# Condition of a transformer layer summed on TensorE between the turns of x, and h of tile 1 rounded before a table load

**Trace summary.** The page is one execution under the profiler, slowest core; times in us unless marked ns, Lnnn a source line. Parts: engine busy times, 40 slices in busy tenths (PEclk is TensorE's granted clock), DMA queues, the critical chain, the costliest instruction groups (busy, mean ns, idle before and its releaser), DMA issues. The chain is left out here.

```text
span 294.5 us, 5485 instructions; the slowest of 8 cores (289.3 to 294.5 us)
## 1 busy us (share of the span) xinstructions
PE 270.6 (92%) x2046; PEld 205.3 (70%) x2046; DVE 207.9 (71%) x475; ACT 156.0 (53%) x318; POOL 100.5 (34%) x109
## 2 busy tenths in 40 slices
PE   7978999989799999698889978999999998999893
PEld 7967877766577677364657677888888877787431
DVE  3774656476758757998889944798784699566693
ACT  2753757486657775676667635546564122313413
POOL 1280400899995443330331110000000006382760
PEclk9998799999799999999999999999999999999999
DMA  7999996394929529280300005964408100110103
GB/s 144 310 298 313 375 324 243 118 226 166 253 100 294 201 98 303 111 288 9 136 2 0 4 0 108 309 228 145 141 2 280 43 0 0 37 40 0 37 0 142
DMA packets 14185, 42.90 MB, mean 146 GB/s; under 512 B 1336, under 2 KB 1860, under 8 KB 11984
## 3 DMA queue, kind: packets, MB, share of 16 engines
q1 hardware_dynamic: 14160, 42.57, 45.1%
HBM read 41.49 MB, written 1.05 MB: 144 GB/s over the span
## 5 line engine op out<-in xcount | busy, mean ns | idle before, releaser
L697 ACT ACTIVATE at_probs<-at_probs,at_neg_max 128x512 f32<-128x512 f32 x64 | 46.0, 720 | 28.6 <-DVE at_neg_max L551 28.3
L1044 PE MATMUL shared<-h_hi,weights 128*128 128x512 f32 (+1 forms) x152 | 42.1, 361 | 3.6 <-DVE h_lo L623 2.3
L889 PE MATMUL at_ps_p<-padded,at_probs 128*128 128x128 f32 x256 | 35.7, 278 | 7.7 <-DVE at_probs_t L561 6.9
L889 PEld LDWEIGHTS at_ps_p<-padded,at_probs 128*128 128x128 f32 x256 | 30.5, 143 | 17.4 <-ACT at_probs L697 7.3
L1543 PE MATMUL ff_acc<-weights,ff_act_hi 128*128 128x512 f32 x128 | 42.1, 409 | 0.0
L398 POOL TENSOR_TENSOR at_probs<-at_probs,at_masked_add 128x512 f32<-128x512 f32 x28 | 32.5, 1187 | 26.4 <-DMA at_probs<-in_fside_Bx16xSxS 26.4
L551 DVE CUSTOM_DVE_ANT_0 at_probs<-shared,at_probs 128x512 f32<-128x512 f32 x48 | 31.5, 686 | 12.0 <-PE shared L872 5.2
L1044 PEld LDWEIGHTS shared<-h_hi,weights 128*128 128x128 f32 x152 | 27.1, 188 | 8.5 <-issue 3.9
L834 PE MATMUL at_ps_m<-weights 128*128 128x512 f32 x108 | 29.9, 419 | 1.4 <-ACT weights L754 1.4
L707 ACT COPY at_probs_t<-at_ps_p 128x512 f32<-128x512 f32 x47 | 26.2, 578 | 6.1 <-PE at_ps_p L889 6.1
L1193 POOL TENSOR_TENSOR rstd<-moments,eps 128x1 f32<-128x1 f32 x4 | 0.8, 190 | 81.1 <-DVE moments L1322 81.1
(11 more groups left out here) (243 smaller groups left out, 554.9 us busy)
## 6 DMA issues: line engine op xcount, KB each, us to landing
at_probs<-in_fside_Bx16xSxS SPq DMA_DIRECT2D x16, 1024.0 KB, 7.3
raw<-in_L_cond_W SPq DMA_DIRECT2D x4, 1024.0 KB, 7.7
at_w_ada<-in_L_cond_W_ada SPq DMA_DIRECT2D x4, 512.0 KB, 10.1
at_raw_b<-in_L_cond_W SPq DMA_DIRECT2D x2, 1024.0 KB, 8.7
ff_raw<-in_L_cond_W SPq DMA_DIRECT2D x2, 1024.0 KB, 6.6
at_probs<-in_x SPq DMA_DIRECT2D x2, 512.0 KB, 7.9
at_probs_t<-in_L_cond_Wv SPq DMA_DIRECT2D x1, 1024.0 KB, 17.5
at_wo<-in_L_cond_Wo SPq DMA_DIRECT2D x1, 1024.0 KB, 11.3
```

The lines of the kernel that those rows point to most:

```text
L697: nc.scalar.activation(tile_of(s, head), tile_of(s, head), ACT.Exp, scale=-1.0, bias=neg_max[s % 2][:, head:head + 1], accum_out=sums[s % ...
L889: last = nc.tensor.transpose(ps_p[u % 2][:, t * P:(t + 1) * P], tile_of(s, head)[:, t * P:(t + 1) * P], ident[:, :])
L1044: last = nc.tensor.matmul(shared.banks[i % SCORE_BANKS][:, tokens], lhs, rhs, start=(k == 0 and tokens.start == 0), stop=(k == len(pairs) ...
```

**Old kernel.**

| what | value |
|---|---|
| median of three runs | 296.68 us |
| the profiled execution, and the span of its slowest core | 296.23 us, 294.5 us |
| spans of the eight cores | 289.3 to 294.5 us |
| busy: TensorE, VectorE, ScalarE, GpSimd | 92%, 71%, 53%, 34% |
| a pass of 128x128 in the warm-up (line 943), 58 of them in a row | 6.64 us |
| two float32 passes of 512 columns in a row (line 834, at_wo) | 1.02 us |
| x of tile 3 normalised by ScalarE (line 747) | 21.19 to 22.00 us |
| DMA share of the stretch from 22 to 26 us | 1.08 |
| first scores (line 872) | 37.80 us |

**Task.**

```python
emb = silu(sin_emb(timestep)) @ W_ada + b_ada          # W_ada is 512 x 1024
scale, shift = split(emb)
x = layernorm(src) * (1.0 + scale) + shift             # src is the rotated x, 512 x 512 per core
q, k, v = x @ Wq + bq, x @ Wk + bk, x @ Wv + bv        # 16 heads of 32
probs = softmax(q k^T / sqrt(32) + attention_bias, masked)
x = x + (probs @ v) @ Wo + bo
h = layernorm(x) * g2 + beta2
x = x + gelu2(h @ W1 + b1) @ W2 + b2
```

**Patch.** The sums of the condition are made by TensorE: silu, repeated over 32 columns, is the stationary operand and W_ada the moving one, accumulated over the four row tiles in two banks. The products stand between the turns of x. VectorE and ScalarE copy 32 equal rows of the sums to SBUF, and eight turns of 32 rows bring them into columns. The loads of W_ada move ahead of those of the first q and k weights, and W_v ahead of the first bias. The rounding of the q and k weights moves behind the normalising of x, the first mask behind a table load. The warm-up becomes 26 products at the start and 10 after the turns. At the end of attention `round_h(1)` moves ahead of the load of the GELU table, `rest_h(1)` ahead of `new_x1` of the last tile, `make_divisor(LAST)` behind `round_h(2)`, and the turn of the last tile one feed ahead.

```diff
@@ -187,7 +187,7 @@
 SLOT_V, SLOT_QW, SLOT_KW, SLOT_X = range(4)
 
 
-WARM_UP = (46, 0, 4, 8, 4, 0)
+WARM_UP, COND_ROWS = (26, 10), 32
 
 
 def attention(nc, a, shared, h):
@@ -238,7 +238,6 @@
         x_in, rot = (probs[:, n:n + T, :].rearrange("p a b -> p (a b)").rearrange("p (i c t f) -> p i c t f", i=2, c=4, t=HX)
                      for n in (SLOTS_X, SLOTS_ROT))
         full = probs[:, SLOTS_FULL:SLOTS_FULL + DT, :]
-        ada_sums = full.rearrange("p a b -> p (a b)").rearrange("p (i n) -> p i n", i=2)
 
         normed, divisors = [probs[:, j, :] for j in range(T)], [probs[:, T + j, 0:P] for j in range(T)]
         raw_v, raw_k = (p[:, :, :, :].rearrange("p a b c -> p a (b c)") for p in probs_t)
@@ -249,7 +248,9 @@
 
         ps_x, ps_m = bank("ps_x"), bank("ps_m")
         ps_ctx, ps_recip = ps_x[:, 0:P], ps_x[:, P:2 * P]
-        ps_cond, ps_warm = ps_p[0][:, 0:2 * DT], ps_p[1][:, 0:P]
+        ps_cond, ps_warm = ps_p[0][:, 0:2 * DT * COND_ROWS].rearrange("p (k n) -> p k n", n=COND_ROWS), ps_p[1][:, 0:P]
+        ps_sums = [bank_[0:COND_ROWS, :] for bank_ in (ps_m, ps_x)]
+        cond_sums = full[0:COND_ROWS, 0:2, :]
 
         table_in, rows_in, wo_in = sem("table_in"), sem("rows_in"), sem("wo_in")
         ada_in = [sem(f"ada_in{i}") for i in range(DT)]
@@ -257,7 +258,7 @@
         v_in, x_landed, mask_landed = sem("v_in"), [sem(f"x_landed{i}") for i in range(2)], sem("mask_landed")
         bias_landed = [sem(f"bias_landed{i}") for i in range(SLOTS)]
         zeroed, consts, chain, waved = sem("zeroed"), sem("consts"), sem("chain"), sem("waved")
-        ada_scaled, ada_summed = sem("ada_scaled"), sem("ada_summed")
+        sums_filled, sums_copied = sem("sums_filled"), [sem(f"sums_copied{i}") for i in range(2)]
         cond_summed, cond_made, cond_chain = sem("cond_summed"), sem("cond_made"), sem("cond_chain")
         turned_x, rotated = sem("turned_x"), sem("rotated")
         stats_made, rstd_chain, rstd_made, negated = sem("stats_made"), sem("rstd_chain"), sem("rstd_made"), sem("negated")
@@ -345,13 +346,13 @@
                 sp.dma_start(columns[:, :], a["columns"]).then_inc(table_in, 16)
                 for i in range(2):
                     sp.dma_start(x_in[:, i, :, :, :].rearrange("p c t f -> p (c t f)"), a["x"][:, i, :]).then_inc(x_landed[i], 16)
+                for k in range(DT):
+                    sp.dma_start(w_ada[:, k, :], a["L1_cond_W_ada"][k * P:(k + 1) * P]).then_inc(ada_in[k], 16)
                 for which, (out, name) in enumerate(((raw_q, "wq"), (raw_k, "wk"))):
                     sp.dma_start(out[:, 0, :], a[name][:, 0, :]).then_inc(first_in[which], 16)
-                for k in range(DT):
-                    sp.dma_start(w_ada[:, k, :], a["L1_cond_W_ada"][k * P:(k + 1) * P]).then_inc(ada_in[k], 16)
                 sp.dma_start(mask_in[:, :, :], by_rows(a["mask"])).then_inc(mask_landed, 16)
+                sp.dma_start(raw_v, a["L1_cond_Wv"].rearrange("(t p) n -> p t n", p=P)).then_inc(v_in, 16)
                 load_bias(0)
-                sp.dma_start(raw_v, a["L1_cond_Wv"].rearrange("(t p) n -> p t n", p=P)).then_inc(v_in, 16)
                 sp.dma_start(rows[:, :, :], a["attention_rows"].partition_broadcast(P)).then_inc(rows_in, 16)
                 sp.dma_start(raw_q[:, 1:, :], a["wq"][:, 1:, :]).then_inc(rest_in[0], 16)
                 sp.dma_start(raw_k[:, 1:, :], a["wk"][:, 1:, :]).then_inc(rest_in[1], 16)
@@ -415,6 +416,7 @@
                 for t in range(T):
                     inverse_deviation(t)
                 pool.wait_ge(first_rounded, 2)
+                pool.wait_ge(cond_made, 1)
                 g_.tensor_tensor(wk[1][:, 0, :], raw_k[:, 0, :], wk[0][:, 0, :].bitcast(F32), ALU.subtract).then_inc(first_split_k, 1)
                 pool.wait_ge(x_hi, 1)
                 pool.wait_ge(x_full_v, 3)
@@ -487,17 +489,13 @@
                         v.bn_stats(stats[:, t, :], x1[:, t, :]).then_inc(stats_made, 1)
                         dve.wait_ge(stats_made, 2 * t + 1)
                         v.bn_aggr(moments[:, t, :], stats[:, t, :]).then_inc(stats_made, 1)
-                for i in range(2):
-                    k = HX * i + 1
-                    dve.wait_ge(ada_in[k], 16)
-                    dve.wait_ge(ada_scaled, i + 1)
-                    v.scalar_tensor_tensor(ada_sums[:, i, :], w_ada[:, k, :], silu[:, k:k + 1], ada_sums[:, i, :], ALU.mult,
-                                           ALU.add).then_inc(ada_summed, 1)
                 dve.wait_ge(first_rounded, 1)
                 v.scalar_tensor_tensor(wq[1][:, 0, :], raw_q[:, 0, :], DH ** -0.5, wq[0][:, 0, :].bitcast(F32),
                                        ALU.mult, ALU.subtract).then_inc(first_split_q, 1)
+                dve.wait_ge(sums_filled, 2)
+                v.tensor_copy(cond_sums[:, 1, :], ps_sums[1]).then_inc(sums_copied[1], 1)
                 dve.wait_ge(cond_summed, 1)
-                v.tensor_tensor(cond[:, :, :].rearrange("p c k -> p (c k)"), ps_cond, columns[:, COL_B_ADA:COL_B_ADA + 2 * DT],
+                v.tensor_tensor(cond[:, :, :].rearrange("p c k -> p (c k)"), ps_cond[:, :, 0], columns[:, COL_B_ADA:COL_B_ADA + 2 * DT],
                                 ALU.add).then_inc(cond_chain, 1)
                 dve.wait_ge(cond_chain, 1)
                 v.tensor_scalar(cond[:, 0, :], cond[:, 0, :], 1.0, None, ALU.add).then_inc(cond_made, 1)
@@ -672,10 +670,11 @@
                 take_ctx(STEPS - 1)
                 rest_h(0)
                 scale_normal(2)
+                rest_h(1)
                 new_x1(LAST)
                 scale_normal(LAST)
-                for j in range(1, T):
-                    rest_h(j)
+                rest_h(2)
+                rest_h(LAST)
 
             @block.scalar
             def _(act):
@@ -733,19 +732,15 @@
                         nc.scalar.activation(rot[:, i, 2 * c:2 * c + 2, :, :].rearrange("p c t f -> p (c t f)"),
                                              x_in[:, i, 2 * c:2 * c + 2, :, :].rearrange("p c t f -> p (c t f)"),
                                              ACT.Identity, scale=waves[:, 0, HT + c:HT + c + 1]).then_inc(turned_x, 1)
+                for t in range(T):
+                    act.wait_ge(mean_made, t + 1)
+                    nc.scalar.activation(x1[:, t, :], x1[:, t, :], ACT.Identity, scale=rstd[:, t:t + 1],
+                                         bias=shifted_mean[:, t:t + 1]).then_inc(x_normal, 1)
                 for which, (w, source, scale) in enumerate(((wq, raw_q, DH ** -0.5), (wk, raw_k, 1.0))):
                     act.wait_ge(first_in[which], 16)
                     nc.scalar.activation(w[0][:, 0, :], source[:, 0, :], ACT.Identity, scale=scale).then_inc(first_rounded, 1)
-                for t in range(T):
-                    if t in (0, HX):
-                        act.wait_ge(waved, 3)
-                        act.wait_ge(ada_in[t], 16)
-                        nc.scalar.activation(ada_sums[:, t // HX, :], w_ada[:, t, :], ACT.Identity, scale=silu[:, t:t + 1]).then_inc(ada_scaled, 1)
-                    if t == HX:
-                        convert_mask(0)
-                    act.wait_ge(mean_made, t + 1)
-                    nc.scalar.activation(x1[:, t, :], x1[:, t, :], ACT.Identity, scale=rstd[:, t:t + 1],
-                                         bias=shifted_mean[:, t:t + 1]).then_inc(x_normal, 1)
+                act.wait_ge(sums_filled, 1)
+                nc.scalar.copy(cond_sums[:, 0, :], ps_sums[0]).then_inc(sums_copied[0], 1)
                 act.wait_ge(cond_made, 1)
                 act.wait_ge(x_turned, T)
                 for k in range(DT):
@@ -756,6 +751,7 @@
                 nc.scalar.activation(full[:, 1, :], ps_s[1][:, :], ACT.Identity, scale=cond[:, 0, 1:2],
                                      bias=cond[:, 1, 1:2]).then_inc(x_full_a, 1)
                 nc.scalar.preload_act_table_set("exp_and_others")
+                convert_mask(0)
                 act.wait_ge(v_in, 16)
                 for half in (slice(0, HX), slice(HX, T)):
                     nc.scalar.activation(wv[0][:, half], raw_v[:, half], ACT.Identity).then_inc(v_rounded, 1)
@@ -804,11 +800,11 @@
                 take_turned(STEPS - 1, 2)
                 round_h(0)
                 copy_recip(STEPS - 1)
+                round_h(1)
+                make_divisor(2)
                 nc.scalar.preload_act_table_set("gelu_apprx_sigmoid_and_others")
-                make_divisor(2)
-                round_h(1)
+                round_h(2)
                 make_divisor(LAST)
-                round_h(2)
                 round_h(LAST)
 
             @block.tensor
@@ -962,20 +958,37 @@
                 pe.wait_ge(shared.ident_made, 3)
                 keep_warm(WARM_UP[0])
 
-                for j in range(T):
-                    keep_warm(WARM_UP[1 + j])
+                def condition_from(k):
+
+                    pe.wait_ge(waved, 3)
+                    pe.wait_ge(ada_in[k], 16)
```

(31 more changed lines are left out.)

**Effect.** Run time went down by 2.7%.

The changed kernel takes 288.81 us (median of 4 runs, 287.44 to 289.96) against 296.68 us before (296.62 to 296.98). The ratio is 0.9726, with a 95% interval of 0.9692 to 0.9759, so about 8.1 us less. The forecast was 290.8 us with a range from 288.6: right in its direction, too small, and just missed by its range (296.68 x 0.9726 is 288.55 us). The profiled execution took 287.44 us; its slowest core is core 0 with 285.6 us, against core 3 with 294.5 us before.

The account below looks back on a forecast made before the run. In two stretches, the start and the end of attention, TensorE waits for a chain on other engines. Gains of 4.5 + 1.8 = 6.3 us give about 290.4; with 0.4 allowed, 290.8 us, range 288.6 to 293.2.

Parts of the forecast that it names:

- the start: Start of the kernel: condition at 23.2 us, 3.4 us earlier; first scores at 33.3 us, about 4.5 us earlier.
- The two claims on the way there: Projections: granted clock rises from 0.50 to 1.00; then x_lo splits and ScalarE's rounding of W_v set the pace.
- the rival: Before W_ada lands: idle TensorE drops to half clock, eight products take 13.8 us, projections stay 0.50; 298 us, slower 0.03.
- 0.4 for late landings: Allowance of 0.4 us for loads landing late, taking the forecast time from about 290.4 to 290.8 us.
- the size of the end, 1.8 us: End of attention: the last tile's h comes at about 176.2 us, after a second wait at 178.05 before; 1.8 us gained.
- the earlier turn of the last tile: End of attention: moving this turn ahead by one feed brings the last tile's h earlier, within the 1.8 us gained.
- the steps pass the start's gain on: Steps between start and end of attention: bound by engines, they should pass on the start's 4.5 us.

**Why the prediction was right or wrong.**

**The main cause.** The condition is ready earlier, and TensorE runs the projections at its full clock. Before, scale and shift are first applied 26.1 us into the run (mean of eight cores), after it 23.1 us; from there to the first scores it is 10.7 us before and 9.6 after. So the first scores start 4.1 us earlier (36.8 to 32.7), 3.0 from the condition and 1.1 from the way behind it. With the start of the change alone the kernel took 291.65 us where the kernel before took 296.71. The end of attention is the smaller part: alone it made 294.52 us. In the mean span of all cores and executions the start alone gave 5.2 us, the end alone 2.1, and both together, the change, 7.6.

**Right: the start.** The forecast put the condition at 23.2 us and the scores 4.5 us earlier, at 33.3; measured were 23.1, 4.1 and 32.7. That the condition met its forecast is luck in part: on the four cores that kept their clock it came at 22.2 us, a microsecond sooner than forecast, and on the four that lost it at 24.0. Three other profiles with the same sums and the ten late warm-up products, in which one core, none and one fell there, have the first scores at 31.5, 31.6 and 31.8 us, 5 us and more ahead of the kernel before. The two claims on the way there hold. The granted clock of the projections rose from 0.50 to 1.00; with the old sums, but 64 columns wide and the wait behind them filled, the way from the condition to the scores fell from 10.7 to 9.36 us. And at full clock the x_lo splits (the low parts of x) and the rounding of W_v set the pace: on core 0 after the change the splits end at 29.66 us and the products with x_lo start at 29.81, and ScalarE takes q at 31.65, right behind its rounding of W_v (from 29.75). The first mask, which now stands ahead of that rounding (0.63 us), is one thing that lies on this way after the change and not in the kernel with the old sums, 9.6 us against 9.36. The ten warm-up products ahead of the projections are needed for it: without them seven of eight cores fell to half clock, and the way took 10.24 us in the mean instead of 9.6. ScalarE, which no longer scales W_ada and rounds the q and k weights only afterwards, normalises the last tile of x at 18.1 us instead of 20.3 in the mean; TensorE's products with W_ada then set the time of the condition (the last one starts at 20.2); how much of the 3.0 us the order of the loads gives was not tried.

**Right, but small: the rival.** The strongest way to end slower was half clock after the wait for W_ada. It came true on four of eight cores, but for 3.4 us and not for the whole start: two passes of 512 columns took 1.91 us instead of 1.02, and these cores' scores started at 33.0 to 33.8 us against 31.2 to 32.1 on the others. The projections were at full clock again, so it ended far from 298 us. It cost such a core 1.3 us: from its first product with W_ada to the scores it took 21.4 to 21.8 us against 20.1 to 20.6. With eight more warm-up products at the start no core fell, and the kernel took 288.56 us against 288.81, no difference that can be told.

The sum of the forecast was 4.5 us at the start, 1.8 at the end, nothing in the steps, less 0.4 for late landings: 5.9. Measured in the mean of the cores were 4.1, 2.7 and 1.3 us, together 8.1.

**Failed: the size of the end, 1.8 us.** Here a term of the sum was mis-sized, since it was read from core 3 alone. From the last scores to the last product with W1 that core took 66.0 us before, at full clock, and so did core 5; the six others were granted 0.50 after TensorE's wait of 2.31 us for h of tile 1 and took 67.3 to 68.6 us. After the change all eight take 64.5 us, so the gain is 1.5 us on two cores, 2.8 to 4.1 on six, 2.7 in the mean. Two cores of the kernel before, busy times by stretch (after the comma TensorE's, and before the last two figures its granted clock), core 0 first (its first feed starts at 167.2 us), then core 3 (171.4 us):

```profile
168.00:172.00 4.00, 4.00 (x26) 4.00 (x25) 1.03 (x4) 0.00 (x0) 0.00 (x0) 0.66 0.00 0
```

```profile
168.00:172.00 4.00, 1.69 (x13) 1.53 (x14) 3.16 (x8) 1.93 (x8) 1.06 (x2) 1.00 0.01 2
```

With the reordered end alone, in the otherwise old kernel, no core was at half clock there and all took 64.5 us. In the five profiles with the new end none of 40 cores fell there, in the three with the old one 18 of 24. One step in the 1.8 us was wrong altogether: the earlier turn of the last tile brings nothing, since it waits for its divisor. With the turn back behind the second feed that stretch was 0.5 us shorter, not longer.

**Failed: "the steps pass the start's gain on" and nothing more.** They did pass it on; with the start alone they took 112.3 us; no stage shows the 0.4 us for late landings. But the forecast took the slowest core's steps as fixed. Core 3 of the profile before needed 115.6 us for them, in which it was at half clock for 3.4 us around 79 us; core 0 after needed 112.1. Between the two slowest cores the start gave 4.0, the steps 3.5 and the end 1.5 us (together 9.0, and 8.9 in the spans). In the mean of the cores the steps gave 1.3 us, which no line of the change asks for. Here a term was put at nothing.

The traces show how core 3 lost its time. A small VectorE operation, which takes 0.16 us elsewhere, took 1.31 us, as long as the GpSimd sum that started beside it; the probabilities that TensorE waited for came later, it stood idle for 1.77 us instead of 0.62, and at 78.0 us the clock fell. Core 3 of the kernel before, then the same place on its core 0:

```profile
74.64 1.31 DVE L567 TENSOR_SCALAR at_spoilt<-at_neg_max 128x4 f32<-128x4 f32 x1
74.66 1.26 POOL L407 TENSOR_TENSOR x<-x,at_cond_rows 128x512 f32<-128x512 f32 x1
...
76.69 0.63 PE L889 MATMUL at_ps_p<-padded,at_probs 128*128 128x128 f32 x4 [1.77 <-DVE at_probs_t L561]
```

```profile
73.46 0.16 DVE L567 TENSOR_SCALAR at_spoilt<-at_neg_max 128x4 f32<-128x4 f32 x1
73.48 1.27 POOL L407 TENSOR_TENSOR x<-x,at_cond_rows 128x512 f32<-128x512 f32 x1
...
74.36 0.63 PE L889 MATMUL at_ps_p<-padded,at_probs 128*128 128x128 f32 x4 [0.62 <-DVE at_probs_t L561]
```

The stall at this place is on all three cores of the kernel before that had half clock in their steps, and on four more of the 64 cores profiled: five of the seven fell, and the two that did not took 111.7 and 112.2 us for their steps, no longer than usual. It struck 5 of 24 cores in the three kernels with the old start and 2 of 40 in the five with the new one. Half clock in the steps for any reason struck as many, 5 of 24 and 2 of 40. Whether the change makes it rarer or the draw was kind stays open.

**The clock differs between cores of one program.** After the change four of eight cores were at half clock in the start and none of them in the projections. The Trainium skill, in "TensorE: Matmul & The Clock Gate", Part 1 on the clock gate, says of the rise of the clock that the same kernel sees it at different points from run to run; these traces show the like for the fall, between cores: behind the same wait of 2.31 us for h 18 of 24 cores fell and six did not. From 180 to 220 us TensorE is busy for 40.00 of 40 us on all eight cores at a granted clock of 1.00, before and after. The same section of the Trainium skill says to budget 1.95 GHz for sustained dense products on all cores; the traces of this kernel show 2.4 GHz, and the measurement decides. So that stretch gave nothing to the difference.

**What to carry to other kernels.**

Where a wait leaves TensorE idle, price it twice: the wait, and the products behind it at half clock; look at that stretch on every core before taking a number from the slowest. When the time is the slowest of eight cores, sum by stages and by the mean of the cores, and expect single gains of a microsecond to vanish in the time. Before putting a difference between two profiles down to an edit, look at a kernel without the edit in a second profile: the start with the filled wait came 1.1 us earlier in the mean than that of the change, and so did the same unfilled start in the kernel with the old end. Before moving an instruction ahead, see what else it waits for: the turn waited for its divisor in either place.

**What the runs showed of the hardware.**

- An idle stretch of about 2 us can lose the clock, and not on every core. In the four kernels with 26 warm-up products the six cores that fell behind the wait for W_ada had stood idle for 1.97 to 3.12 us, the 26 others for at most 1.89. But with the old sums made 64 columns wide three cores stood idle for 2.4 to 2.9 us around 15 us and kept it, behind the wait of 2.31 us for h 18 of 24 cores fell, and without the ten late warm-up products seven of eight fell behind a wait of 1.4 us. The fall lasted 3.4 us, on some cores 6.8.
- The fall can come when the wait is over. On core 0 after the change the wait for W_ada ended at 12.02 us, the first two passes ran at full speed (1.02 us), and the half clock shows from 12 to 18 us (0.82, 0.50 and 0.82 in stretches of 2 us); on core 0 before, the first feed started at 167.2 us and the clock was 0.66 in the mean from 168 to 172.
- TensorE can lose its clock while it is busy with one-column products: on core 2 of the kernel before the half clock begins at 24.5 us, and its 32 passes of one column, from 22.33 us on without a gap, took 4.8 us instead of the 3.63 of core 3.
- A stretch of 3.4 us at half clock cost what was bound by TensorE in it: 1.5 us at the first feeds (49.4 against 47.9 us from the first to the last product with W1), 1.3 us in the sums of the condition, 0.4 to 1.1 us in the projections, where other engines also held it up.
- A VectorE operation on 128x4 numbers took 0.16 us, and 1.31 us where a GpSimd sum of 1.26 us started 0.02 us after it; on another core, with the same 0.02 us between them, it took 0.16.
